# Retrieval with alternating down and up products, and an earlier start of the first time mixing

## The edit

In the first mixing TensorE turns the rows of batches 0 and 1 before it projects any context. DVE makes the keys of batch 1 and the first product with the values ahead of the statistics of the second row group, and ACT takes the exponentials of batch 1 ahead of that group's roots.

In retrieval the opening loop over the 24 one-hot blocks of the first chunk gives ACT one of the four narrow one-hots of each block from the fifth on. TensorE's order in a pair becomes down product n+1, up product n, down product n+2, up product n+1. The last pair closes each tile's sum by itself, so that DVE waits for one tile at a time. The split of the next chunk's columns moves ahead of the last up products. The last dense tiles are stored one by one from the SyncE queue, and the gathered tiles' store is split in two.

```diff
         if first:
+            pe.wait_ge(zeroed, 2)
+            turn(0)
+            turn(1)
             pe.wait_ge(W_in[0], 16)
             project_k(0, 0)
-            pe.wait_ge(zeroed, 2)
-            turn(0)
             pe.wait_ge(W_in[1], 16)
             project_v(0, 0)
-            turn(1)
         else:
             turn(0)
...
         weigh(0)
         if first:
+            weigh(1)
             roots(1)
         for i in range(B):
-            if i + 1 < B:
+            if i + 1 < B and (i or not first):
                 weigh(i + 1)
             if first:
                 context_k(i, 0)
...
         if first:
+            make_keys(1)
+        dve.wait_ge(w_ready, 1 if first else 2)
+        value(0)
+        if first:
             at = row_group(1, at)
...
         for i in range(B):
-            if first and i + 1 < B:
+            if first and 0 < i < B - 1:
                 make_keys(i + 1)
             sums(i)
...
+    GH, HW = 1, 4
+    HB = N0 + 2 - HW
+
+    def far_before(done):
+
+        return HB * GH + GA[0] * min(done, EB) + GA[1] * max(done - EB, 0)
+
...
+        for a in range(begun[-1], TG):
+            sp.wait_ge(y_ready, a + 1)
+            sp.dma_start(out[a * P:(a + 1) * P, :], X[:, a, :]).then_inc(out_last, 16)
+        sp.wait_ge(out_last, 16 * tiles[-1])
...
+        pool.wait_ge(added, NU - S)
+        pool.dma_start(out[TG * P:N - P, :].rearrange("(a p) c -> p a c", p=P), X[:, TG:NT - 1, :]).then_inc(stored, 16)
         pool.wait_ge(added, NU)
-        pool.dma_start(out[TG * P:N, :].rearrange("(a p) c -> p a c", p=P), X[:, TG:NT, :]).then_inc(stored, 16)
-        pool.wait_ge(y_ready, TG)
-        pool.dma_start(out[begun[-1] * P:TG * P, :].rearrange("(a p) c -> p a c", p=P), X[:, begun[-1]:TG, :]).then_inc(stored, 16)
+        pool.dma_start(out[N - P:N, :], X[:, NT - 1, :]).then_inc(stored, 16)
...
-        def hidden(n, q):
+        def hidden(n, h, q):
             cols = tiles[q] * P
+            pe.wait_ge(edl_ready, n + 3)
+            pe.wait_ge(sl_ready, n + 1)
+            for c in range(DC):
+                for m, (w, x) in enumerate(((edh, xh), (edh, xl), (edl, xh))):
+                    last = pe.matmul(h_ps[h][:, 0:cols], lhsT=w[h][:, c, :], rhs=x[:, c, 0:cols],
+                                     start=(c == 0 and m == 0), stop=(c == DC - 1 and m == 2))
+            last.then_inc(h_ready, 1)
+
+        def add_up(n, h, q, closing=False):
+            pe.wait_ge(eul_ready, n + 3)
+            pe.wait_ge(atl_ready, n + 3)
+            for a in range(tiles[q]):
+                for w, x in ((ath, euh), (ath, eul), (atl, euh)):
+                    last = pe.matmul(o_ps[a][:, :], lhsT=w[h][:, a * P:(a + 1) * P], rhs=x[h][:, :], start=False, stop=False)
+                if closing:
+                    pe.matmul(o_ps[a][:, :], lhsT=zero[:, :], rhs=zero[:, 0:1].to_broadcast([P, D]), start=False, stop=True).then_inc(summed, 1)
+            last.then_inc(used, 1)
+
+        def turn(n, q, more, ahead=HB, first=False, last=False):
+            hidden(n + 1, 1, q)
+            if first:
+                begin(q)
+            if more:
+                weigh(n + N0, 0, ahead - 1)
+            add_up(n, 0, q)
+            if more:
+                weigh(n + 1 + N0, 1, ahead)
+            if not last:
+                hidden(n + 2, 0, q)
+            add_up(n + 1, 1, q, last)
+
+        pe.wait_ge(zeroed, 1)
+        for n in range(HW):
+            weigh(n, n % 2)
+        with pe.Fori(HW // 2, N0 // 2) as i:
             for h in range(2):
-                pe.wait_ge(edl_ready, n + h + 3)
-                pe.wait_ge(sl_ready, n + h + 1)
-                for c in range(DC):
-                    for m, (w, x) in enumerate(((edh, xh), (edh, xl), (edl, xh))):
-                        last = pe.matmul(h_ps[h][:, 0:cols], lhsT=w[h][:, c, :], rhs=x[:, c, 0:cols],
-                                         start=(c == 0 and m == 0), stop=(c == DC - 1 and m == 2))
-                last.then_inc(h_ready, 1)
-
-        def add_up(n, q, more, late=True):
-            for h in range(2):
-                if more:
-                    weigh(n + h + N0, h, n + h - 1 if late else None)
-                pe.wait_ge(eul_ready, n + h + 3)
-                pe.wait_ge(atl_ready, n + h + 3)
-                for a in range(tiles[q]):
-                    for w, x in ((ath, euh), (ath, eul), (atl, euh)):
-                        last = pe.matmul(o_ps[a][:, :], lhsT=w[h][:, a * P:(a + 1) * P], rhs=x[h][:, :], start=False, stop=False)
-                last.then_inc(used, 1)
-
-        def end(q):
-            for a in range(tiles[q]):
-                last = pe.matmul(o_ps[a][:, :], lhsT=zero[:, :], rhs=zero[:, 0:1].to_broadcast([P, D]), start=False, stop=True)
-            last.then_inc(summed, 1)
-
-        pe.wait_ge(zeroed, 1)
-        with pe.Fori(0, N0 // 2) as i:
-            for h in range(2):
-                weigh(2 * i + h, h)
+                weigh(2 * i + h, h, 2 * i + h - HW + 1)
         for q in range(NQ):
             pe.wait_ge(xl_ready, DC * (q + 1))
-            hidden(q * EB, q)
-            begin(q)
-            add_up(q * EB, q, q < NQ - 1, q > 0)
-            built = min(NP, max(1, (NO - N0 - q * EB) // 2))
-            if built > 1:
-                with pe.Fori(1, built) as k:
-                    hidden(q * EB + 2 * k, q)
-                    add_up(q * EB + 2 * k, q, True)
-            if built < NP:
-                with pe.Fori(built, NP) as k:
-                    hidden(q * EB + 2 * k, q)
-                    add_up(q * EB + 2 * k, q, False)
-            end(q)
+            n = q * EB
+            hidden(n, 0, q)
+            turn(n, q, q < NQ - 1, n + HB if q else HB, first=True)
+            with pe.Fori(1, NP - 1) as k:
+                turn(n + 2 * k, q, q < NQ - 1, n + 2 * k + HB)
+            turn(n + 2 * NP - 2, q, q < NQ - 1, n + 2 * NP - 2 + HB, last=True)
...
-        def one_hot(n, h, q):
-            done = n - N0 - 2
+        def one_hot(n, h, given, far):
             act.wait_ge(g_ready, n + 1)
-            for g in range(GA[q]):
+            for g in range(given):
                 act.activation(oh1[h][:, g, :], io[:, :], ACT.Abs, scale=-1.0, bias=first[:, 0, n * GR + g:n * GR + g + 1]).then_inc(far_ready, 1)
-            act.wait_ge(far_ready, GA[0] * min(done + 1, EB) + GA[1] * max(done + 1 - EB, 0))
-            for g in range(GA[q]):
+            act.wait_ge(far_ready, far + given)
+            for g in range(given):
                 last = act.activation(oh1[h][:, g, :], oh1[h][:, g, :], ACT.Relu, scale=minus[:, n * GR + g:n * GR + g + 1],
                                       bias=first[:, 1, n * GR + g:n * GR + g + 1])
...
+        def high_x(q):
+            act.wait_ge(xc_in, 16 * q + 16)
+            act.wait_ge(h_ready, q * EB + 2)
+            for c in range(DC):
+                act.activation(xh[:, c, 0:tiles[q] * P], xc[:, c, 0:tiles[q] * P], ACT.Copy).then_inc(xh_ready, 1)
...
             high(n + 1, 1, cols)
+            if k == NP - 1 and q < NQ - 1:
+                high_x(q + 1)
             held, build = n + N0 < NO, n + N0 + 2 < NO
             if held:
                 keep(n + N0, q + 1, k, 0)
             if more:
...
         down_high(1, 1)
+        high_x(0)
         for q in range(NQ):
-            act.wait_ge(xc_in, 16 * q + 16)
-            act.wait_ge(h_ready, q * EB + 2)
-            for c in range(DC):
-                act.activation(xh[:, c, 0:tiles[q] * P], xc[:, c, 0:tiles[q] * P], ACT.Copy).then_inc(xh_ready, 1)
             if q == 0:
-                with act.Fori(0, N0 // 2) as i:
-                    for h in range(2):
-                        keep(2 * i + h, 0, i, h)
+                for n in range(N0):
+                    keep(n, 0, n // 2, n % 2)
+                    if n + 2 >= HW:
+                        one_hot(n + 2, n % 2, GH, GH * (n + 2 - HW))
             for k in range(NP):
                 turn(q, k, q < NQ - 1 or k < NP - 1)
 
...
             weight(n + 1, q, k, 1)
             gathered(js[:1])
             low(n + 1, 1, cols)
+            if k == NP - 1 and q < NQ - 1:
+                split_x(q + 1)
             if more:
                 one_hots(n + N0 + 2, 0, GA[q])
             if ahead:
             one_hots(2 + h, h)
         down_low(1, 1)
         split_x(0)
-        with dve.Fori(2, N0 // 2 + 1) as i:
+        with dve.Fori(HW // 2, N0 // 2 + 1) as i:
             for h in range(2):
-                one_hots(2 * i + h, h)
+                one_hots(2 * i + h, h, GH)
         for q in range(NQ):
             dve.wait_ge(G_ready, min(N0 + q * EB, NO) + 2)
             for k in range(NP):
                 turn(q, k, N0 + q * EB + 2 * k + 2 < NO, q < NQ - 1 or k < NP - 1)
-            if q < NQ - 1:
-                split_x(q + 1)
-            dve.wait_ge(summed, q + 1)
             for a in range(tiles[q]):
+                dve.wait_ge(summed, begun[q] + a + 1)
```

(10 more changed lines are left out.)

## The computation

```python
# first mixing: x + tanh(g) * wkv(w, u, layernorm(x), ctx), a scan over 256 steps
no = max(o, u + kt); A = exp(o - no); E = exp(u + kt - no)
y = (A * p + E * vt) / (A * q + E)
no2 = max(w + o, kt); p, q = exp(w + o - no2) * p + exp(kt - no2) * vt, ...
...
# last feed-forward: x + tanh(g) * retrieve(layernorm(x))
# each row chooses 8 of 4096 experts in each of 4 heads: final_indices, final_scores
w_down = e_down[final_indices]; w_up = e_up[final_indices]
hidden = silu(einsum('btd,bthkd->bthk', x, w_down)) * relu(final_scores)
out = einsum('bthk,bthkd->btd', hidden, w_up)
```

## Where the time went without the edit

| | us |
|---|---|
| median of three runs | 1713.95 |
| profiled execution, its own time | 1718.21 |
| its span in the profile | 1716.5 |
| TensorE matmuls (PE) busy | 1370.1 (80%) |
| VectorE (DVE) busy | 1419.7 (83%) |
| ScalarE (ACT) busy | 937.7 (55%) |
| GpSimd (POOL) busy | 545.1 (32%) |
| granted clock of TensorE, mean | 0.896 |

### One profiled run, no edit

How to read it: one execution, slowest core, us unless ns; L and a number is a source line. 1 busy time by engine, 2 the same in 40 slices (tenths; PEclk the granted TensorE clock), 3 DMA queues, 4 the chain that set the end, 5 groups by cost and what they waited for, 6 DMA issues and landing times. The chain is left out here.

```text
span 1716.5 us, 23588 instructions
## 1 busy us (share of the span) xinstructions
PE 1370.1 (80%) x6594; PEld 1019.2 (59%) x6614; DVE 1419.7 (83%) x3057; ACT 937.7 (55%) x1967; POOL 545.1 (32%) x607
## 2 busy tenths in 40 slices
PE   3888548886999668466675981799989999989987
PEld 2444324445788533344524881699878788867766
DVE  5999868975887698798499998989888799977775
ACT  3467746652333272675434442488787788833332
POOL 0000025553110000000033224147666577746542
PEclk8899879997999866687876995999999999989999
DMA  6230020000000120464100003178887888877774
GB/s 217 92 126 13 1 80 0 0 1 1 1 1 1 46 104 1 150 206 135 56 1 19 25 26 95 49 211 256 230 240 224 229 249 241 255 208 238 220 212 143
DMA packets 92338, 197.44 MB, mean 115 GB/s; under 512 B 16040, under 2 KB 25896, under 8 KB 91488
## 3 DMA queue, kind: packets, MB, share of 16 engines
q0 software_dynamic: 27168, 90.98, 18.9%
q1 hardware_dynamic: 65088, 105.56, 18.7%
HBM read 181.04 MB, written 15.47 MB: 114 GB/s over the span
## 5 line engine op out<-in xcount | busy, mean ns | idle before, releaser
L2554 POOL DMA_INDIRECT L3f_gd<-rows,idx x160 | 188.5, 1178 | 192.9 <-DVE L3f_gd L2788 160.8
L2554 POOL DMA_INDIRECT L3f_gu<-in_L_ffn_e_up,idx x160 | 178.5, 1116 | 73.7 <-issue 46.3
L2622 PE MATMUL L3f_o_ps<-L3f_euh,L3f_ath 128*128 128x512 f32 x352 | 148.2, 421 | 27.1 <-DVE L3f_atl L2766 23.9
L2610 PE MATMUL L3f_h_ps<-L3f_xh,L3f_edh 128*128 128x512 f32 (+1 forms) x384 | 145.1, 378 | 9.1 <-DVE L3f_xl L2772 5.8
L2610 PE MATMUL L3f_h_ps<-L3f_xl,L3f_edh 128*128 128x512 f32 (+1 forms) x384 | 144.4, 376 | 0.0
L2610 PE MATMUL L3f_h_ps<-L3f_xh,L3f_edl 128*128 128x512 f32 (+1 forms) x384 | 144.3, 376 | 0.0
L2622 PE MATMUL L3f_o_ps<-L3f_euh,L3f_atl 128*128 128x512 f32 x352 | 140.2, 398 | 0.0
L2622 PE MATMUL L3f_o_ps<-L3f_eul,L3f_ath 128*128 128x512 f32 x352 | 139.8, 397 | 0.0
L2594 PE MATMUL L3f_g_ps<-L3f_oh 128*128 128x128 f32 x704 | 99.0, 286 | 46.4 <-DVE L3f_oh L2753 40.9
L2762 DVE TENSOR_TENSOR L3f_at<-L3f_at,L3f_G 128x512 f32<-128x512 f32 (+1 forms) x96 | 62.1, 647 | 80.3 <-ACT L3f_at L2666 51.2
L2594 PEld LDWEIGHTS L3f_g_ps<-L3f_oh 128*128 128x128 f32 x704 | 94.4, 200 | 55.0 <-issue 46.2
(11 more groups left out here) (595 smaller groups left out, 3755.8 us busy)
## 6 DMA issues: line engine op xcount, KB each, us to landing
L3f_eu<-in_L_ffn_e_up SPq DMA_DIRECT2D x96, 256.0 KB
L3f_ed<-in_L_ffn_e_down SPq DMA_DIRECT2D x96, 256.0 KB
L2x_ed<-in_L_ffn_e_down SPq DMA_DIRECT2D x32, 256.0 KB, 3.4
rows<-L2x_eo SPq DMA_DIRECT2D x32, 256.0 KB, 2.4
wgu<-in_L_ffn_w_gate_upT SPq DMA_DIRECT2D x4, 1408.0 KB, 7.9
X<-in_x SPq DMA_DIRECT2D x4, 1024.0 KB, 10.1
L0x_V<-in_ctxT SPq DMA_DIRECT2D x8, 512.0 KB, 3.8
L1f_C<-in_ctx SPq DMA_DIRECT2D x2, 2048.0 KB, 13.1
```

The costliest lines, as they stand in the source:

```text
L2554: pool.indirect_dma_start(buf[j % ND][:, :], None, table, bass.IndirectOffsetOnAxis(ap=idx[:, j:j + 1], axis=0)).then_inc(sem[j % ND], 16)
L2610: last = pe.matmul(h_ps[h][:, 0:cols], lhsT=w[h][:, c, :], rhs=x[:, c, 0:cols], start=(c == 0 and m == 0), stop=(c == DC - 1 and m == 2))
L2622: last = pe.matmul(o_ps[a][:, :], lhsT=w[h][:, a * P:(a + 1) * P], rhs=x[h][:, :], start=False, stop=False)
```

## Timing with the edit

The kernel now needs 2.3% less time.

The kernel after takes 1672.81 us, the median of four runs (1671.04 to 1677.92), against 1713.35 us for the kernel before (four runs). The ratio is 0.9774, with a 95% interval of 0.9751 to 0.9797: faster by 2.3%, about 39 us. The forecast was 1676 us.

A forecast was written before the change was run, and what follows sets the result against it. Retrieval was taken as bound by TensorE where its buffers are ready and by its waits elsewhere. Savings of 18 (order) + 9 (seams) + 4 (opening loop) + 4 (end) + 3 (first mixing) = 38 us gave 1676 us, range 1664 to 1690.

The forecast's parts named there:

- The up product came too early: Retrieval on TensorE: after two down products the up product waited for the activations' low half, 23.9 us in 22 places.
- The sum for the order, 18 us: Retrieval's pairs: alternating down and up products removes waits, 15 us in the last turn and some 5 before; say 18.
- the 23.9 us of wait: TensorE's up product in retrieval, waiting in 22 places for the activations' low half; most was expected to go.
- The 5 us for the first two turns: Retrieval's two turns ahead of the last: some 5 us more from alternating, with DVE nearly full there too.
- Seams, 9 us forecast: Between retrieval's turns: splitting the next turn's columns earlier takes away waits of 5.8 and 3.3 us, 9 us.
- The end, 4 us forecast: Kernel's end: four evictions, 2.73 us, and the store started only after all sums; by tile most overlaps, 4 us.
- The first mixing, 3 us forecast: First mixing: DVE, which bounds it, sat idle 4.67 us for turned rows; less a short wait coming back, 3 us.
- The opening loop, 4 us forecast: Retrieval's opening loop: ACT takes one of four narrow one-hots from DVE, 0.23 us in each of 20 rounds, 4 us.
- The strongest way to the other side: Retrieval's 48 pairs each wait once more for an up-side split, 58 us lost, time 1752 us; slower given 0.03.

## Afterwards

### Why the prediction was right

The kernel became 39 us faster (1672.8 us; 1676 forecast, range 1664 to 1690). The main cause is the order of the products on TensorE: put alone into the kernel before it took 1.23% off (ratio 0.9877, 0.9839 to 0.9915, 21 us), and with the old order put back into the kernel after, 15 us were lost again. The second is the earlier split of the next turn's columns: 12 us alone (ratio 0.9929, 0.9905 to 0.9953), 9 us when taken out. So the order is the largest single part, though not more than all the others together: the kernel after with the old order was still 23 us faster than the kernel before (ratio 0.9866).

**The up product came too early.** This was the reasoning, and the chain of waits shows it. In the kernel before, one pair of the last turn, start, us, what:

```profile
1678.89 5.74 PE L3f_o_ps L2622 x24
1684.63 2.73 PE L3f_h_ps L2610 x12
1687.36 0.02 issue
1687.39 0.61 ACT L3f_at L2666
1687.99 0.02 issue
1688.02 0.70 DVE L3f_at L2762
1688.72 0.02 issue
1688.74 0.64 ACT L3f_ath L2671
1689.39 0.02 issue
1689.41 0.70 DVE L3f_atl L2766
1690.11 0.14 issue
1690.25 5.77 PE L3f_o_ps L2622 x24
```

In the kernel after, the same view near the end:

```profile
1649.73 2.72 PE L3f_o_ps L2632 x12
1652.45 2.72 PE L3f_h_ps L2623 x12
1655.17 2.72 PE L3f_o_ps L2632 x12
1657.89 2.72 PE L3f_h_ps L2623 x12
```

Between a first down product and its up product stand silu, the weight, the high half and the low half: 2.89 us from 1687.36 to 1690.25. The old order (two down products, then two up products) covers them with one down product of 2.73 us and so loses a little each time even when ACT and DVE are free; a pair takes 11.36 us (1678.89 to 1690.25). The new order covers them with an up and a down product, 5.44 us, and a pair takes 4 times 2.72, 10.88 us. That is 0.5 us in a pair and 8 us in the 16 pairs of the last turn. The last turn fell by more, by 12 us in all and by 16 us with the order alone. Of the 12, some 2.5 belong to the seam: the first 13 matmuls of the turn ran at the lower clock before and not after. The rest of the difference is in places where the chain is longer, and there the spare 2.6 us of the new order (5.44 less 2.89) count for more.

In most pairs of the kernel before DVE has other work ahead of the low half, which adds 0.5 us. And in five blocks of the last turn of the kernel before, ACT was idle and yet began the silu 1.2 to 2.1 us after the down product had ended. TensorE waited 1.6 to 2.2 us behind each, 10.1 of its 14.7 us of idle time in that turn. One of them, whose down product had ended at 1602.50:

```profile
1604.51 0.60 ACT L2666 ACTIVATE L3f_at<-L3f_h_ps 128x512 f32<-128x512 f32 x1 [2.18 <-remote]
...
1607.86 0.47 PE L2622 MATMUL L3f_o_ps<-L3f_euh,L3f_ath 128*128 128x512 f32 x1 [2.18 <-DVE L3f_atl L2766]
```

With the order alone changed, ACT began such a silu 1.3 to 1.4 us late in four blocks of that turn, and TensorE waited behind none of them (a fifth, 5.8 us late, it did wait for: last section). What makes these starts late is not shown.

**The sum for the order, 18 us, was right in size**: 15 to 21 were measured. It was right in part by luck. The forecast took 15 us for the last turn by letting all of TensorE's idle time there go, 3.8 us in each 50. Of 14.7 us only 5.0 went (8.7 with the order alone). The rest came out of the busy time, 7.3 us: the two up products of a pair take 5.44 us in place of 5.74 when no wait stands ahead of them, which by this estimate is 5 us in 16 pairs, and the clock behind the seam gave some 2.5. That most of the 23.9 us of wait would go held narrowly, as 10.6 us stayed. The 5 us for the first two turns are not shown: they became 8 and 6 us shorter with the order alone, but no longer when the old order was put back into the kernel after.

In the last turn 190.5 us stand against 16 pairs at 10.88 us, 174 us. One late load of down weights took 5.7 of these 16 us (last section); for the others the traces name no single cause.

**Seams, 9 us forecast, 9 to 12 measured.** The waits of 5.8 and 3.3 us went, as forecast, but the sum came out through two things that it left out and that pull in opposite ways. One is a new wait: TensorE now comes to the opening of the second turn's sums before DVE has emptied the last ones, and stands for 2.6 us. The other is what follows a wait: in the kernel before the granted clock was 0.80 in the 12 us behind the first seam and in the 14.5 us behind the second. The matmuls there, before the change:

```profile
1288.06 0.80 PE L2610 MATMUL L3f_h_ps<-L3f_xh,L3f_edh 128*128 128x512 f32 x1 [5.80 <-DVE L3f_xl L2772]
...
1288.66 0.63 PE L2610 MATMUL L3f_h_ps<-L3f_xl,L3f_edh 128*128 128x512 f32 x1
1289.08 0.63 PE L2610 MATMUL L3f_h_ps<-L3f_xh,L3f_edl 128*128 128x512 f32 x1
```

and after it:

```profile
1271.33 0.58 PE L2623 MATMUL L3f_h_ps<-L3f_xh,L3f_edh 128*128 128x512 f32 x1
...
1271.75 0.40 PE L2623 MATMUL L3f_h_ps<-L3f_xl,L3f_edh 128*128 128x512 f32 x1
1271.99 0.39 PE L2623 MATMUL L3f_h_ps<-L3f_xh,L3f_edl 128*128 128x512 f32 x1
```

They start 0.43 us apart behind the wait, at the lower clock of 1.2 GHz, and 0.23 us apart at the higher (from 1271.75 to 1271.99; the 0.42 us ahead of that follow the closing of a sum). Ten or so at the lower cost 2 us more at each seam. The Trainium skill, "TensorE: Matmul & The Clock Gate", section "What's actually happening", says that the slow state is the default and activity releases it. The trace agrees: the matmuls behind the wait of 5.8 us start at the lower clock, and from 1292.9 us on, with TensorE busy, they are 0.23 us apart. The new wait of 2.6 us was followed by the lower clock in one trace of the kernel after (granted clock 0.57 from 1279 to 1283 us) and by the full one in the other, so a wait does not always cost that much.

**The end, 4 us forecast, 4.9 measured**: from the end of the sums to the end of the span 8.2 us before and 3.3 after. **The first mixing, 3 us forecast, 2.9 measured**: the first scan starts at 29.72 in place of 32.66 us, and the lead is still 3.1 us at the last batch.

**The opening loop, 4 us forecast, was mis-sized.** It took 44.3 us before and 44.1 after, and putting the old loop back into the kernel after gave a ratio of 0.9791 against 0.9776, 3 us and inside the interval. Over four traces with each loop the means are 44.8 and 43.2 us. The forecast took 0.23 us a block off DVE as if DVE alone set the pace. The steady pace did fall from 1.62 to 1.50 us a block, 0.12 us, in every trace; over 20 blocks that is 2.4 us. DVE now waits for TensorE's one-hot product in every second block (0.16 us at 1090.06), which waits for its operands: ACT's copy of the result and its two steps of the one-hot are 0.60, 0.39 and 0.49 us, about as long as DVE's block. Whether the 2.4 us show in the length is hidden by stalls at the start of the loop: DVE stood for 2.4 us once near 1070 us in this trace, for 2.2 us in two of the four traces with the old loop, and not so in others. Traces with one and the same loop differ by up to 4 us in its length. What caused the stall is open.

**The strongest way to the other side did not come about.** It was that every pair would wait once more for the splitting of the up weights into halves, 58 us in all at an assumed 1.2 us each. The up product's waits became fewer (22 to 8). The forecast's reason was that every buffer still has three products between its uses; the traces agree with it but do not test it apart.

### What to carry to other kernels

When one engine runs pairs A A B B and each B needs its A through a chain on other engines, compare the length of that chain with the work that stands between. Here 2.89 us of chain stood behind 2.73 us of cover; the order A B A B with the same work doubles the cover, and was worth more than the 0.5 us a pair that an undisturbed pair shows, since the chain is longer whenever one of its engines has other work or starts late. Count a wait of TensorE at the price of the wait and, where the granted clock falls, of the slower matmuls behind it; and where work moves from one engine to another in a tight loop, time the whole loop and not the engine relieved.

### What the runs showed of the hardware that was not expected

A late load can stop TensorE although the load is for a later block, through an engine that works in order. This is the longest wait in the last turn of the kernel after, timeline:

```profile
1524.83 4.56 SPq L2543 DMA_DIRECT2D L3f_ed<-in_L_ffn_e_down  x2
...
1532.09 0.69 DVE L2782 TENSOR_TENSOR L3f_at<-L3f_at,L3f_G 128x512 f32<-128x512 f32 x1
...
1536.25 0.63 ACT L2671 ACTIVATE L3f_edh<-L3f_ed 128x512 fp32r<-128x512 f32 x1 [5.59 <-DMA L3f_ed<-in_L_ffn_e_down]
...
1536.79 0.61 ACT L2686 ACTIVATE L3f_ath<-L3f_at 128x512 fp32r<-128x512 f32 x1
...
1538.35 0.47 PE L2632 MATMUL L3f_o_ps<-L3f_euh,L3f_ath 128*128 128x512 f32 x1 [3.81 <-DVE L3f_atl L2786]
```

The activations were ready at 1532.78 (1532.09 and 0.69). ACT, which works in the order of its program, stood for 5.59 us at the copy of a later block's down weights, and made their high half only behind it, 4.0 us late. TensorE waited 3.81 us and is put down as waiting for the low half. The up product behind the wait took 4.57 us in place of 2.72, most of it at the lower clock: 5.7 us in all. The block had been issued at 1524.83, and it came over 11 us later.

Such waits of ACT for down weights are longer with the new order: 2.6 to 9.9 us in retrieval in its five traces, 0.2 to 2.9 in the three with the old. They do not set the length of the last turn: with the old opening loop in the kernel after ACT waited 2.6 us, against 9.9, and the turn took 190.2 us against 190.5. Nor is every long wait a load: with the new order alone in the kernel before TensorE once waited 5.57 us; a late block held ACT for 2.52 us of it, but ACT had also stood for 6.42 us ahead of the silu of that block, whose down product had ended 5.8 us before. No run shows why.

The DMA engines were busy 95% of 1520 to 1540 us in the kernel after, 66% with the queue of the gathers, which GpSimd issues, and 28% with that of the block loads, which SyncE issues. The Trainium skill, "DMA: Bandwidth & Descriptors", section "Issuing engines are not separate DMA queues", has it that transfers issued by SyncE and by GpSimd run on the same 16 engines and interleave. These shares agree with it; no run took the gathers or the stores away, so which of them makes the load late stays open.
